# A vision tower with a mixture of experts: weight splits and the threshold search moved inside the expert loop

## The edit

On ScalarE, the high halves of expert 1's two weights move from the heads of blocks 2 and 3 to steps 10 and 12 of block 1; those of later experts move from the heads of the second and third chunk to step m = 1 of the first and m = 4 of the second chunk, and all stand behind the wait for the product of that step. On VectorE, the low quarters of expert 1's weights move from the search rounds at the ends of blocks 1 to 4 to the first four steps of blocks 2 and 3; the quarters of the even weights of later experts move from the second chunk to the first; and the search round of an even step moves from ahead of `moe_low(s)` to behind it. On TensorE the sum of the first count moves from step 9 to step 11.

```diff
                     if m % 2 and 1 <= n <= 5:
                         i = 8 * (n - 1) + m // 2 - 1
-                        if n == 1 and m <= 3:
-                            i = 0 if m == 1 else -1
                         if 0 <= i < 32:
                             sum_counts(i)
...
             for s in range(E * NC * KH):
                 e, c, m = s // (NC * KH), s // KH % NC, s % KH
                 w = MCHUNKS[c][1]
-                if s in (2 * KH, 3 * KH):
-                    high_part(FIRST_W + W_MOE + s // KH)
-                if e >= 1 and e + 1 < E and c in (1, 2) and m == 0:
-                    high_part(FIRST_W + W_MOE + 2 * e + 1 + c)
                 act.wait_ge(m1_mm, s + 1)
+                if s in (10, 12):
+                    high_part(FIRST_W + W_MOE + s // 2 - 3)
+                if e >= 1 and e + 1 < E and (c, m) in ((0, 1), (1, 4)):
+                    high_part(FIRST_W + W_MOE + 2 * e + 2 + c)
                 if s >= 4:
                     act.wait_ge(m_hid, s - 3)
...
                 n, m = s // KH, s % KH
+                if n in (2, 3) and m < SPLITS:
+                    low_quarter(FIRST_W + W_MOE + n, m)
                 if n >= NC and n + NC < E * NC:
                     e, c = steps[n]
-                    if c == 1 and m >= KH - SPLITS:
+                    if c == 0 and m >= KH - SPLITS:
                         low_quarter(FIRST_W + W_MOE + 2 * e + 2, m - (KH - SPLITS))
                     if c == 2 and m < SPLITS:
                         low_quarter(FIRST_W + W_MOE + 2 * e + 3, m)
-                if m % 2 == 0 and 1 <= n <= 4 and s > KH:
-                    search(8 * (n - 1) + m // 2)
                 moe_low(s)
                 if s == 2:
                     move_logits(3)
...
                 if s == 6:
                     search(0)
+                if m % 2 == 0 and 1 <= n <= 4 and s > KH:
+                    search(8 * (n - 1) + m // 2)
                 if m == KH - 1 and 1 <= n <= 4:
                     for i in range(4, 8):
                         search(8 * (n - 1) + i)
                         if i % 2:
                             moe_out1(*steps[n - 1], (i - 4) // 2)
-                        if i >= 6:
-                            low_quarter(FIRST_W + W_MOE + 2 + (n - 1) // 2, 2 * ((n - 1) % 2) + i - 6)
```

## The computation

```python
def _L1_ffn_ref(x, gate_weight, w1, b1, w2, b2):
    B, L, D = (4, 256, 256)
    E, H = (8, 1024)
    CAPACITY = 6
    logits = jnp.einsum('bld,ed->ble', x, gate_weight)
    expert_k = B * L * CAPACITY
    kth_val = jnp.sort(logits.reshape(-1))[expert_k - 1]
    mask = (logits >= kth_val).astype(x.dtype)
    gates = logits * mask
    h = jax.nn.gelu(jnp.einsum('bld,ehd->bleh', x, w1) + b1, approximate=True)
    y = jnp.einsum('bleh,edh->blde', h, w2) + b2.T[None, None]
    out = jnp.einsum('blde,ble->bld', y, gates)
    return out
...
h = h + _L1_ffn_ref(_layernorm(h, axis=-1), ...)
```

## Where the time went without the edit

| what | value |
|---|---|
| time, median of 3 | 968.47 us (968.24 to 968.78) |
| the profiled execution | 968.78 us, span 967.0 us |
| TensorE (PE) busy | 927.7 us (96%) |
| VectorE (DVE) busy | 579.5 us (60%) |
| ScalarE (ACT) busy | 544.5 us (56%) |
| PE busy, 640 to 660 us | 20.00 of 20.00 us, 149 matmuls |
| PE busy, 575 to 585 us | 10.00 of 10.00 us, 76 matmuls |
| L1130 DVE, low quarter of a weight, 128x512 | 84 times, 708 ns each |
| granted TensorE clock | 0.998 |

### Its profile

The page is one execution under the profiler, slowest core; times in us unless marked ns, Lnnn a source line. Parts: engine busy times, 40 slices in busy tenths (PEclk is TensorE's granted clock), DMA queues, the critical chain, the costliest instruction groups (busy, mean ns, idle before and its releaser), DMA issues.

```text
span 967.0 us, 18628 instructions
## 1 busy us (share of the span) xinstructions
PE 927.7 (96%) x7135; PEld 861.8 (89%) x7135; DVE 579.5 (60%) x1251; ACT 544.5 (56%) x1569; POOL 154.9 (16%) x173
## 2 busy tenths in 40 slices
PE   5999999999799999999999999999999999999998
PEld 5878888888776878888788999999999999999998
DVE  5566574747899676675746778545463445445343
ACT  4665465644675565564653747555665647565452
POOL 0332122211000122121210000521111011111011
PEclk9999999999999999999999999999999999999999
DMA  9310000001000210000001111202010110100001
GB/s 329 132 44 1 1 2 2 1 2 49 40 1 0 89 44 2 1 2 1 2 1 45 45 44 45 88 1 88 2 53 36 45 44 30 60 1 1 1 14 39
DMA packets 8796, 34.46 MB, mean 36 GB/s; under 512 B 642, under 2 KB 5122, under 8 KB 5380
## 3 DMA queue, kind: packets, MB, share of 16 engines
q1 hardware_dynamic: 8708, 33.28, 9.6%
HBM read 32.06 MB, written 1.22 MB: 34 GB/s over the span
## 4 chain that ended last, share of the span: by engine, by line
issue 31%; PE 27%; POOL 5%; DVE 2%; ACT 1%; POOLq 0%; DVEq 0%; ACTq 0%
PE D L574 10%; PE O L574 7%; POOL h L362 4%; PE S L574 2%; PE O L740 2%; PE T L726 2%; PE S L715 2%; PE S L709 1%; POOL h L374 1%; PE O L854 1%; POOL vbuf L372 1%; DVE probsT L1310 0%; ACT probs L998 0%; PE T L867 0%; PE T L619 0%
## 5 line engine op out<-in xcount | busy, mean ns | idle before, releaser
L1530 DVE TENSOR_TENSOR hid<-work,hid 128x300 fp32r<-128x300 f32 (+1 forms) x256 | 137.3, 563 | 177.2 <-ACT hid L1102 176.4
L574 PE MATMUL O<-hid,wslot 128*128 128x300 f32 (+3 forms) x1680 | 240.0, 301 | 0.0
L574 PEld LDWEIGHTS O<-hid,wslot 128*128 128x128 f32 x1680 | 232.4, 188 | 0.6
L574 PE MATMUL D<-xn,wslot 128*128 128x300 f32 (+3 forms) x1368 | 220.9, 307 | 0.0
L574 PEld LDWEIGHTS D<-xn,wslot 128*128 128x128 f32 x1368 | 197.6, 189 | 3.4
L1098 ACT ACTIVATE work<-D,prm 128x300 f32<-128x300 f32 (+1 forms) x128 | 66.5, 520 | 167.6 <-PE D L574 167.1
L998 ACT ACTIVATE probs<-S,negmax 111x111 f32<-111x111 f32 (+1 forms) x352 | 117.8, 359 | 53.5 <-DVE negmax L1295 53.2
L553 POOL TENSOR_TENSOR probs<-probs,rsum 111x444 f32<-111x444 f32 (+1 forms) x88 | 81.0, 921 | 379.8 <-DVE rsum L1303 379.8
L574 PE MATMUL S<-xn,wslot 128*128 128x300 f32 (+3 forms) x864 | 135.6, 304 | 0.0
L574 PEld LDWEIGHTS S<-xn,wslot 128*128 128x128 f32 x864 | 124.7, 190 | 0.3
L362 POOL TENSOR_TENSOR h<-h,work 128x300 f32<-128x300 f32 (+1 forms) x56 | 49.6, 906 | 285.0 <-DVE work L1549 285.0
(11 more groups left out here) (174 smaller groups left out, 1164.1 us busy)
## 6 DMA issues: line engine op xcount, KB each, us to landing
raw<-in_moe SPq DMA_DIRECT2D x16, 1024.0 KB, 4.8
raw<-in_attn SPq DMA_DIRECT2D x7, 1024.0 KB, 4.8
work<-in_x SPq DMA_DIRECT2D x2, 1008.0 KB, 8.2
w2f<-in_attn SPq DMA_DIRECT2D x1, 1024.0 KB, 12.1
raw<-in_ffn SPq DMA_DIRECT2D x1, 1024.0 KB, 4.6
w2f<-in_ffn SPq DMA_DIRECT2D x1, 1024.0 KB, 5.0
raw<-in_x SPq DMA_DIRECT2D x2, 504.0 KB, 6.2
out<-h SPq DMA_DIRECT2D x3, 300.0 KB, 2.7
```

The costliest lines, as they stand in the source:

```text
L574: mm = pe.matmul(psum, a, b, start=(first and k == 0), stop=(k == 3 * n - 1))
L1530: nc.vector.tensor_tensor(moe_hid(s, 1), moe_g(s)[:, 0:w], moe_hid(s, 0).bitcast(F32), ALU.subtract).then_inc(m_hid, 1)
```

## A guess before measuring

TensorE was taken to set the time, busy 20.00 of every 20 us; losses of 3.3 + 1.6 + 3.1 + 2.0 = 10.0 us were taken as 9 for overlap. Predicted 977.5 us, 8 times in 10 between 972.5 and 981.0.

## Measured

Change in run time: +1.2%.

The changed kernel takes 980.00 us (median of 4 runs, 979.19 to 981.09) against 968.62 us before: a ratio of 1.0118, with a 95% interval of 1.0101 to 1.0136. It is 11.4 us slower.

A forecast was written before the change was run, and what follows sets the result against it.

The forecast's parts named there:

- ScalarE spends 0.81 us per step where TensorE spends 0.83: Up products: ScalarE has nothing to spare, a high half takes 1.91 us, and later ScalarE steps come about 1.8 us late.
- The term was 2.0 us: Experts 2 to 6: a row delayed 2.9 us is wanted for its bank after 2.5 us, 0.4 us lost each.
- the high half at the fifth step of the second chunk costs nothing: Later experts: the high half at m = 4 falls ahead of a down product and costs nothing.
- in block 1 the first search waits for the late row and its count comes 2.3 us late: Expert 0, second chunk: count at 542.6, wanted at 540.3; second high half makes the next 1.0 us late; 3.3 us together.
- the quarters cost 0.8 us in each of blocks 2 and 3: Chunks three and four: 0.7 us low quarters share VectorE with a 0.94 us search round; 0.8 us lost each, 1.6 us.
- 3.1 us in block 4: Expert 1's first chunk: has both the late ScalarE and the low quarters, costing about 3.1 us.
- some of it overlaps, so I take 9: Whole sum: the 10.0 us is cut to 9, since a late TensorE gives the other engines time.
- The way to the other side: Banks and count have more slack than read; moved work hides, freed VectorE time lifts a hitch: 967.5 us; faster 0.04.

## Looking back

### Why the prediction had the direction and most of the size, and where its steps missed

The main cause of the slowdown is that the high halves of the weights were moved from the heads of blocks, where ScalarE idles behind a down product, into the up products, where it is as busy as TensorE. With them put back to the heads and all else as changed, the kernel took 972.80 us for 980.00: 7.2 of the 11.4 us came back. Moved alone in the kernel before, they took it from 968.26 to 973.84 us. Most of the rest is the low quarters of the weights, placed among the search rounds: in blocks 2 and 3, where neither the moved high halves (-0.01 and 0.00 us) nor the moved search (-0.01 and 0.01 us) lost anything alone, 1.24 and 1.33 us were lost. The order of search and hidden row alone costs 1.07 us.

- Said: ScalarE spends 0.81 us per step where TensorE spends 0.83, so a 1.9 us instruction there is never caught up inside an up product. The mechanism was right: with the high half in it, the first chunk of each of experts 2 to 6 lost 0.53 us (2.63 in five) to a bank that ScalarE gave free 0.06 us before TensorE used it; with the halves at the heads those chunks lost 0.00. The term was 2.0 us, for 2.63 measured: it counted a wait (0.4 us forecast, 0.28 shown as idle) and not that the engine loses more from start to start than it shows as idle. The step with the wait was 0.45 us longer, and the one behind it 0.09.
- Said: the high half at the fifth step of the second chunk costs nothing, as a down product follows. Right: no second chunk of an expert from 1 on grew by over 0.01 us.
- Said: in block 1 the first search waits for the late row and its count comes 2.3 us late, the next 1.0 us, 3.3 together. The first wait was 2.21 us, right, though it cost 2.55 us from start to start. The loss up to block 2 was 4.08 us. The second count showed no wait in the profiled execution, where TensorE itself had slowed: after the 2.21 us of idling its granted clock fell to 0.50 (1.2 GHz), and 12 matmuls took 2.57 us for 1.76. The prediction did not have this step.
- Said: the quarters cost 0.8 us in each of blocks 2 and 3. The mechanism was right, its size off: 1.24 and 1.33. The instructions it named, two quarters and a search round, sum to 2.34 us; the low halves of two hidden rows, which stand in the same stretch, are not in that sum. Two late counts cost 0.90 and 0.33 us from start to start, where the trace showed 0.63 and nothing as idle. With no high half moved into an up product these blocks lost the same (1.23 and 1.34), and with search and hidden row in the old order they still lost 0.79 and 0.93: two quarters, two rows and a round take VectorE 2.91 us, and TensorE needs 1.90 for two steps and a count.
- Said: 3.1 us in block 4, where the late ScalarE and the quarters meet. Right in size: 2.87. With the high halves put back to the heads it was 1.33, with high halves alone moved 0.72; together the two cost 0.82 us more than their sum. Why is not shown: with the search put ahead of the hidden row again the block still lost 2.44 us, so the search order is at most 0.43 us of it.
- The step that failed: "some of it overlaps, so I take 9". The terms summed to 10.0 and the loop lost 12.15 us. TensorE was the engine that bound the loop and it took up nothing: what the other engines gain while it waits spares it only the next wait, and no matmul is made good. The 977.5 us forecast was 2.5 us short of the 980.0 measured: 1.0 us for that reason and 2.15 us for the undersized terms, less 0.85 us by which the loop of the profiled execution began earlier, which nobody had forecast and which brought the number closer by luck; some 0.2 us are not placed.
- The way to the other side, that banks and counts have more slack than the rows show, did not come true: the bank was missed by 0.28 us and the count by 2.21.

What stays open: the three parts alone were not all run. The quarters' own 3.5 us is the distance between two kernels, 972.80 us (high halves at heads) and 969.33 us (search order alone), which differ also in the place of one count and of the even weights' high halves. Alone, high halves and order sum to 6.65 us (5.58 and 1.07), so with 3.5 for the quarters 10.1 of the 11.4 us are accounted for by parts, and the remaining 1.3 is put down to what they do together. The sum of the first count, moved from step 9 to step 11, was not moved alone; block 1 lost 0.69 us with it and the search moved, and 0.90 with the search alone moved, so no cost of it is seen.

### What to carry to other kernels

When one engine is the bound, look at where each other engine idles by its plan, and put its long instructions there: the idle time of ScalarE was in stretches of 4.2 to 7.7 us while down products ran. A high half at the second step of an up product cost 0.53 us, and one at the fifth step of a second chunk, with a down product behind it, cost nothing. An average busy share (56%) says that there is room; only the timeline of a stretch says where. And where an in-order engine holds a small, urgent instruction (a count) behind a large or late one, every delay of the late one becomes a delay of the engine that binds.

### What the hardware showed that was not expected

In the profiled execution the granted clock of TensorE fell to 0.50 (1.2 GHz) after its wait of 2.21 us in block 1 and was back at full (2.4 GHz) by 547 us. The windows of the kernel after:

```profile
541.00:541.50 0.50, 0.00 (x0) 0.00 (x0) 0.40 (x3) 0.50 (x1) 0.00 (x0) 1.00 0.00 0
541.50:542.00 0.50, 0.15 (x2) 0.15 (x2) 0.50 (x3) 0.50 (x1) 0.00 (x0) 1.00 0.00 0
542.00:542.50 0.50, 0.50 (x5) 0.50 (x6) 0.18 (x1) 0.50 (x2) 0.00 (x0) 1.00 0.00 0
542.50:543.00 0.50, 0.50 (x5) 0.50 (x5) 0.00 (x0) 0.50 (x3) 0.00 (x0) 0.80 0.00 0
543.00:543.50 0.50, 0.50 (x4) 0.50 (x3) 0.32 (x1) 0.50 (x3) 0.00 (x0) 0.50 0.00 0
...
545.50:546.00 0.50, 0.50 (x4) 0.50 (x3) 0.43 (x3) 0.32 (x1) 0.00 (x0) 0.50 0.17 49
546.00:546.50 0.50, 0.50 (x5) 0.50 (x4) 0.50 (x3) 0.00 (x0) 0.00 (x0) 0.78 0.00 0
546.50:547.00 0.50, 0.50 (x5) 0.50 (x5) 0.03 (x1) 0.00 (x0) 0.00 (x0) 1.00 0.00 0
```

The columns are the start and end of the stretch, its length, then busy time and instructions of PE, PEld, DVE, ACT and POOL, the granted clock, the DMA share and GB/s. Twelve products of the up phase took 2.57 us from start to start (542.10 to 544.67) where the same twelve of block 2 took 1.76 (555.00 to 556.76), and the first twelve of the down phase 2.29 (545.02 to 547.31) where those of the kernel before took 1.74. The two kernels whose longest wait for a count in block 1 was 1.26 us (high halves alone moved, and the change with the search first) kept 1.00 from 540 to 548 us. That the wait brought the drop on is the order of events in one trace; it was not tried by itself. Its net price is an estimate: 2.57 - 1.76 + 2.29 - 1.74 = 1.4 us, less the wait that it hid at the next count (ready at 544.52, due at about 543.85), so about 0.7 us. Without it the 4.08 us up to block 2 would be about 3.4, near the 3.3 forecast. The times do not confirm this price: the profiled execution, with a mean clock of 0.996, took 979.99 us, three others that show a mean clock of 1.000 took 980.00, 980.00 and 979.19, and one at 0.995 took 981.09.

The other surprise is the price of a late count: most cost TensorE 0.2 to 0.35 us beyond the idle time shown, in all five kernels that had late counts. With the search order alone moved, a wait of 0.63 us lengthened two steps by 0.89. The first product behind a late count began 0.25 us after it (541.85 to 542.10, 559.45 to 559.70), and 0.14 us after one in time (537.60 to 537.74).
